# A six-stage decoder on eight cores: scores and their transposes in one ring of four PSUM banks

## The edit

The ring has four banks, and the transposes' own bank is gone. A group's transposes are written back into the bank that held its scores. The scores of a group therefore wait until the copy of the transposes of the group four before it has been made (a pair waits for that of its second group); before, they waited for the last reader of the scores three before, for both groups of a pair. The transposes of a group wait once, for all four exponentials; before, they waited for the copy of the previous group's transposes and then for the exponentials two by two. All four lists of steps have a new order; a number of steps change places by one or a few positions, and the filler matmuls at the end (warm) go from 1, 17, 2, 8, 4, 5, 1 to 3, 15, 2, 4, 9, 5, 1.

```diff
-S_BANKS = 3
+S_BANKS = 4
...
 ORDERS = {
     "PE": (
...
-        "h.oT0 j.kx i.PT0 i.S1 h.oT1 i.PV0 i.PT1 h.y j.kT i.PT2 i.S2 j.v i.PV1 i.PV2 j.xT i.PT3 i.S3 i.PT4 j.q "
-        "i.PV3 i.PV4 i.PT5 i.PO0 j.qT i.PT6 j.S0 i.PV5 i.PO1 i.PV6 i.PT7 j.S1 i.PV7 j.PT0 i.PO2 j.PV0 j.PT1 i.oT0 "
-        "j.S2 j.PT2 i.y j.PV1 j.PV2 j.PT3 j.S3 j.PT4 j.PV3 j.PT5 j.PO0 j.PV4 j.PT6 j.PV5 j.PT7 j.PO1 k.xqT j.PV6 "
-        "j.PV7 k.GV0 j.PO2 k.GV1 k.GV2 j.oT0 k.GV3 k.warm1 j.y k.warm17 l.xqT k.warm2 l.GV0 l.GV1 l.GV2 l.GV3 "
-        "k.warm8 k.hT0 k.warm4 k.hT1 k.y l.warm5 l.hT0 l.hT1 l.warm1 l.y"),
+        "h.oT1 j.kx i.PT0 h.y i.PT1 i.PT2 i.PV0 j.kT i.S2 i.PT3 i.PV1 i.PV2 j.v i.S3 j.xT i.PT4 i.PO0 j.q i.PT5 "
+        "i.PV3 i.PV4 i.PT6 i.PV5 j.qT i.PT7 i.PO1 j.S0 i.PV6 i.PV7 i.PO2 j.S1 j.PT0 j.PT1 i.oT0 j.PV0 j.S2 j.PV1 "
+        "j.PT2 j.PT3 i.y j.S3 j.PV2 j.PT4 j.PO0 j.PT5 j.PV3 j.PT6 j.PV4 j.PV5 j.PT7 j.PV6 k.xqT j.PO1 j.PV7 j.PO2 "
+        "k.GV0 k.GV1 k.GV2 j.oT0 k.warm3 j.y k.GV3 k.warm15 l.xqT k.warm2 l.GV0 l.GV1 l.GV2 l.GV3 k.warm4 k.hT0 "
+        "k.warm9 k.hT1 k.y l.warm5 l.hT0 l.hT1 l.warm1 l.y"),
...
-        pT_bank, pv_bank = bank[3], bank[4:6]
+        pv_bank = bank[4:6]
...
                 def S_latent(s, g, ph=ph):
...
-                    pe.wait_ge(*scores_read(ph, s, g - S_BANKS))
+                    pe.wait_ge(sem["pT_sb"], ph.at("pT_sb", s, g - S_BANKS))
...
                 def S_pair(s, p, ph=ph):
...
-                    for g in pair:
-                        if scores_read(ph, s, g - S_BANKS):
-                            pe.wait_ge(*scores_read(ph, s, g - S_BANKS))
+                    if ph.at("pT_sb", s, pair[1] - S_BANKS) > 0:
+                        pe.wait_ge(sem["pT_sb"], ph.at("pT_sb", s, pair[1] - S_BANKS))
...
                 def PT(s, g, ph=ph):
-                    if ph.at("pT_sb", s, g - 1) > 0:
-                        pe.wait_ge(sem["pT_sb"], ph.at("pT_sb", s, g - 1))
+                    pe.wait_ge(sem["p_exp"], ph.at("p_exp", s, HG * g + HG - 1))
                     for j in range(HG):
-                        if j % 2 == 0:
-                            pe.wait_ge(sem["p_exp"], ph.at("p_exp", s, HG * g + j + 1))
-                        mm = pe.transpose(pT_bank[:, j * T:(j + 1) * T], probs[:, g % 2, j, :], ident[:, :])
+                        mm = pe.transpose(s_bank(ph, s, g)[:, j * T:(j + 1) * T], probs[:, g % 2, j, :], ident[:, :])
                     mm.then_inc(sem["pT_ps"], 1)
...
                 def PT(s, g, ph=ph):
...
                     nc.scalar.copy(probsT[:, g % 2, :, :].rearrange("p h t -> p (h t)"),
-                                   pT_bank[:, :]).then_inc(sem["pT_sb"], 1)
+                                   s_bank(ph, s, g)[:, :]).then_inc(sem["pT_sb"], 1)
```

More of the change, by code:

```diff
@@ L86 @@
     "PE": (
[15 rows of a table removed]
-    "ACT": (
[13 rows of a table removed]
[15 rows of a table added]
+    "ACT": (
[13 rows of a table added]
     "DVE": (
[1 row of a table removed]
[1 row of a table added]
         "a.rec3 a.o2 a.o3 b.R1 b.M1 a.y a.stats a.aggr a.var a.xn b.R2 b.R3 b.M3 c.q b.rec0 b.o0 b.rec1 b.o1 c.R0 "
[4 rows of a table removed]
-        "e.aggr e.var e.xn f.W0 g.down g.norm f.W1 f.D0 g.Q0 g.Q1 f.A f.D1 g.R0 g.Q2 f.y f.stats f.aggr f.var g.Q3 "
[8 rows of a table removed]
-        "l.hscale0 l.hscale1 k.y k.stats l.round0 k.aggr l.round1 k.var k.xn l.y l.stats l.aggr l.var l.xn"),
[4 rows of a table added]
+        "e.var f.zT e.xn f.W0 g.down g.norm f.W1 f.D0 g.Q0 g.Q1 f.A f.D1 g.R0 g.Q2 f.y f.stats f.aggr f.var g.Q3 "
[8 rows of a table added]
+        "l.hscale1 k.y k.stats l.round0 k.aggr l.round1 k.var k.xn l.y l.stats l.aggr l.var l.xn"),
     "POOL": (
-        "a.K0 a.v a.K1 b.K0 c.kx b.K1 c.K0 a.var c.q c.K1 c.K2 d.kx c.K3 b.v d.K0 b.var d.q d.K1 c.qT d.qT d.K2 "
-        "d.K3 c.var e.xT d.var f.xT e.D0 e.D1 e.var g.down g.norm f.D0 g.Q0 f.D1 g.Q1 g.vl g.Q2 f.var g.Q3 h.down "
-        "h.norm h.Q0 h.Q1 h.Q2 h.Q3 i.kx h.vl g.var i.q i.K0 i.K1 i.K2 j.kx i.K3 i.qT j.K0 h.var j.qT j.K1 j.K2 j.q "
+        "a.K0 a.v a.K1 b.K0 b.v c.kx b.K1 c.K0 c.K1 a.var c.qT c.q c.K2 c.K3 d.kx d.K0 b.var d.qT d.K1 d.K2 d.K3 "
+        "d.q c.var e.xT d.var f.xT e.D0 e.D1 e.var g.down g.norm f.D0 g.Q0 f.D1 g.Q1 g.Q2 f.var g.vl g.Q3 h.down "
+        "h.norm h.Q0 h.vl h.Q1 h.Q2 i.kx h.Q3 g.var i.q i.K0 i.K1 i.K2 j.kx i.qT i.K3 h.var j.qT j.q j.K0 j.K1 j.K2 "
         "j.K3 i.var k.residual j.var k.var l.residual l.var"),
@@ L212, in s_bank @@
         return bank[slot(ph, s, g)]
[L214 to L226, removed]
     def v_of(s):
@@ L728, in H @@
                     else:
-                        pe.wait_ge(sem["p_exp"], phases[1].at("p_exp", NB - 1))
+                        pe.wait_ge(sem["pT_sb"], phases[1].at("pT_sb", NB - 1))
                     for f in range(4):
@@ L783, in GV @@
                         pe.wait_ge(wsum, WSUM_STEPS)
-                        pe.wait_ge(sem["p_exp"], cross1.at("p_exp", NB - 1))
                         pe.wait_ge(sem["pT_sb"], cross1.at("pT_sb", NB - 1))
```

## The computation

```python
x = layernorm(x + self_attn(x))          # units a, b: 16 heads, causal
x = layernorm(x + cross_attn(x, ctx))    # units c, d: 32 heads of 8
x = layernorm(x + lora_experts(x))       # units e, f
x = layernorm(x + latent_attn(x))        # units g, h: 16 heads, causal
x = layernorm(x + cross_attn(x, ctx))    # units i, j: 32 heads of 8
x = layernorm(x + bit_linear_ffn(x))     # units k, l

# inside an attention
logits = einsum('bqhd,bkhd->bhqk', q, k) * scale     # S
w = softmax(logits, axis=-1)                         # R, M, X
attn = einsum('bhqk,bkhd->bqhd', w, v)               # PT, PV, PO, rec, o
return attn.reshape(b, n, DIM) @ Wout + bout         # oT, y
```

## The kernel as it stood

| what | value |
|---|---|
| device time, median of 3 runs | 219.11 us (217.99 to 219.46) |
| profiled execution, its own time | 218.86 us |
| its span on the slowest core | 217.1 us (cores 213.2 to 217.1 us) |
| TensorE matmul busy | 192.8 us, 89% of the span |
| TensorE weight load busy | 140.1 us, 65% |
| VectorE busy | 151.1 us, 70% |
| ScalarE busy | 125.1 us, 58% |
| GpSimd busy | 63.7 us, 29% |
| chain of waits, by engine | TensorE 62%, VectorE 16%, issue 8%, ScalarE 5% |

### Its profile

How to read it: one execution, slowest core, us unless ns; L and a number is a source line. 1 busy time by engine, 2 the same in 40 slices (tenths; PEclk the granted TensorE clock), 3 DMA queues, 4 the chain that set the end, 5 groups by cost and what they waited for, 6 DMA issues and landing times.

```text
span 217.1 us, 4281 instructions; the slowest of 8 cores (213.2 to 217.1 us)
## 1 busy us (share of the span) xinstructions
PE 192.8 (89%) x1458; PEld 140.1 (65%) x1466; DVE 151.1 (70%) x392; ACT 125.1 (58%) x305; POOL 63.7 (29%) x91
## 2 busy tenths in 40 slices
PE   8689988999999999799979699999999889888881
PEld 8454555467655579588779489888756535457660
DVE  0186576684566836873777968885688798979984
ACT  2047766677787836436439464535384768870560
POOL 6031153360802003411338222452643600201011
PEclk9999999999999999999999889999999999999998
DMA  4759999960150049400000000000003300000001
GB/s 58 217 157 266 328 323 284 276 174 3 18 175 5 2 145 299 140 3 0 0 0 3 0 0 2 3 0 0 5 0 95 122 3 0 5 2 0 3 0 48
DMA packets 9365, 17.17 MB, mean 79 GB/s; under 512 B 4256, under 2 KB 6560, under 8 KB 8320
## 3 DMA queue, kind: packets, MB, share of 16 engines
q1 hardware_dynamic: 9344, 16.90, 26.7%
HBM read 16.63 MB, written 0.26 MB: 78 GB/s over the span
## 4 chain that ended last, share of the span: by engine, by line
PE 62%; DVE 16%; issue 8%; ACT 5%; DMA 3%; SPq 2%; POOL 2%; POOLq 0%; ACTq 0%; DVEq 0%
PE bank L600 9%; PE bank L590 9%; PE bank L673 6%; PE bank L628 4%; PE bank L555 4%; DVE kdiag L1098 4%; PE bank L766 3%; PE bank L733 3%; DMA w_self<-in_self_bqkv 3%; PE bank L618 2%; PE bank L691 2%; PE bank L744 2%; PE bank L735 2%; PE bank L686 2%; PE bank L651 2%
## 5 line engine op out<-in xcount | busy, mean ns | idle before, releaser
L1104 DVE TENSOR_REDUCE row_max<-bank 128x4 f32<-128x512 f32 x48 | 31.8, 686 | 11.5 <-PE bank L590 11.4
L888 ACT ACTIVATE probs<-bank,row_max 128x128 f32<-128x128 f32 x112 | 33.2, 375 | 5.4 <-DVE row_max L1104 5.3
L895 ACT COPY probsT<-bank 128x512 f32<-128x512 f32 x48 | 28.2, 588 | 10.1 <-PE bank L600 9.6
L600 PE MATMUL bank<-ident,probs 128*128 128x128 f32 x192 | 31.4, 284 | 1.8 <-ACT probsT L895 1.1
L600 PEld LDWEIGHTS bank<-ident,probs 128*128 128x128 f32 x192 | 21.6, 143 | 12.2 <-ACT probsT L895 6.3
L1444 POOL TENSOR_TENSOR rs<-var,minus_half 128x1 f32<-128x1 f32 x12 | 7.1, 589 | 68.0 <-DVE var L1188 68.0
L590 PE MATMUL bank<-kdiag,qkT 64*128 64x512 f32 x80 | 22.6, 639 | 0.6 <-POOL kdiag L1429 0.2
L479 PE MATMUL bank<-ones 128*128 128x128 f32 x124 | 17.4, 292 | 1.0 <-POOL ones L1375 1.0
L1429 POOL TENSOR_TENSOR kdiag<-qkT,cross_mask 128x512 f32<-128x512 f32 x16 | 16.4, 1040 | 6.1 <-ACT qkT L846 6.1
L479 PEld LDWEIGHTS bank<-ones 128*128 128x128 f32 x124 | 16.4, 207 | 1.8 <-POOL ones L1375 1.0
L1113 DVE TENSOR_TENSOR probs<-bank,row_max 128x512 f32<-128x512 f32 x20 | 13.7, 687 | 1.8 <-PE bank L600 0.8
(11 more groups left out here) (207 smaller groups left out, 397.4 us busy)
## 6 DMA issues: line engine op xcount, KB each, us to landing
raw<-in_lat_o SPq DMA_DIRECT2D x1, 2048.0 KB, 18.8
w_lora_w<-in_lora_w SPq DMA_DIRECT2D x1, 1280.0 KB, 20.7
raw<-in_lat_kv SPq DMA_DIRECT2D x1, 1024.0 KB, 10.5
w_lora_w<-in_lat_q SPq DMA_DIRECT2D x1, 1024.0 KB, 13.0
w_lora_w<-in_lora_w SPq DMA_DIRECT2D x1, 1024.0 KB, 6.0
raw<-in_bit_gate SPq DMA_DIRECT2D x1, 1024.0 KB, 5.8
raw<-in_bit_val SPq DMA_DIRECT2D x1, 1024.0 KB, 9.3
raw<-in_bit_out SPq DMA_DIRECT2D x1, 1024.0 KB, 11.9
```

Source lines behind the costliest of these rows:

```text
L600: mm = pe.transpose(pT_bank[:, j * T:(j + 1) * T], probs[:, g % 2, j, :], ident[:, :])
L888: nc.scalar.activation(probs[:, g % 2, j, :], s_bank(ph, s, g)[:, j * T:(j + 1) * T], ACT.Exp, bias=row_max[:, slot(ph, s, g), j:j + 1]).t ...
L895: nc.scalar.copy(probsT[:, g % 2, :, :].rearrange("p h t -> p (h t)"), pT_bank[:, :]).then_inc(sem["pT_sb"], 1)
L1104: V.tensor_reduce(row_max[:, slot(ph, s, g), :], s_bank(ph, s, g)[:, :].rearrange("p (h t) -> p h t", h=HG), AX_X, ALU.max, negate=True).t ...
```

## Timing with the edit

New time over old: 0.9667, so faster.

The changed kernel takes 211.4 us (median of 4 runs, 210.67 to 211.61) against 218.71 us before (217.99 to 219.46, 4 runs). The ratio is 0.9667, with a 95% interval of 0.9640 to 0.9694: 3.3% or 7.3 us faster. The forecast was 216.2 us with a range of 213.2 to 219.5 us, so the direction was right and the size less than half of what came.

The account below looks back on a forecast made before the run. TensorE was taken to bound the attentions, though not everywhere in the same way. Gains of about 1.2, 0.8 and 0.9 us, together 2.9 us off 219.1, gave 216.2 us, with a range of 213.2 to 219.5 us.

Parts of the forecast that it names:

- the mechanism: Second cross attention: copy and next transposes alternate (0.62, 0.67, 0.59 us) on one shared bank; the change removes that.
- 0.8 us there from earlier scores: Second cross attention: 0.8 of TensorE's 2.53 us idle goes, as earlier scores keep VectorE and ScalarE fed.
- 0.9 us for the self and latent attentions and the handovers: Self and latent attentions and handovers between units: a further 0.9 us gained, an estimate without a row of its own.
- waits for the copy, 1.7 us in all, of which 1.2 to go: TensorE waits that a copy ends: 1.1 + 0.6 = 1.7 us, of which about 1.2 expected to go.
- the first cross attention has 0.41 us to give: First cross attention: TensorE is busy 19.59 of 20.00 us, so it has only 0.41 us to give.
- the other side: Banks held until copied; ten groups' transposes start 0.29 us later, orders bring nothing: 222 us; slower by over 1%: 0.10.

## Looking back

### Why the prediction was right in direction and too small by more than half

**The main cause of the measured 7.3 us is the ring together with lists made for it; neither alone gains.** The ring with the old lists took 222.6 us, the new lists with the old banks 243.5 us, the kernel before 217.75 us beside them, and both together 211.4 us. From the end of the first unit to the end of the last, 4.8 us are gone on cores that nothing else disturbed (178.9 to 174.0 us). On the slowest core of the profiled executions another 2.5 us are gone: 1.1 us of a VectorE instruction that ran long beside one of GpSimd, and 1.5 us of granted clock. What the pair removes is best seen at the transposes on core 0: busy and idle time together they took TensorE 32.8 us before and 29.0 after, 3.8 of that core's 6.7 us, and the 6.3 us for which their weight loads had waited for the copy of the previous group's transposes fell to zero. Putting the wait for the copy back alone made the changed kernel 23.5 us slower, so its lists do rest on that freedom. They rest on the early scores too: with the scores' old wait put back alone it was 13.5 us slower. How the gain divides between the two freedoms stays open.

**Right: the mechanism.** The forecast said that copy and transposes alternate in the second cross attention because all groups share a bank, and that the ring ends this. In the chain of after, two copies stand back to back, and eight transposes run as one piece of 1.13 us. The two units of that attention gained 2.0 us, all of it in the second (12.05 to 9.84 us; the first became 0.2 us longer). The forecast had 0.8 us there from earlier scores, besides a share of the copy's waits that it did not place; whether the earlier scores gave 0.8 us no run shows. Its 0.9 us for the self and latent attentions and the handovers had no row behind it: they gave 0.6 and 0.7 us, besides the 1.1 us of the long VectorE instruction.

**Wrong, the mis-sized term: waits for the copy, 1.7 us in all, of which 1.2 to go.** That number was taken from the rows of matmuls. A transpose is a weight load and a matmul, and the wait stands in front of the weight load, while the matmuls issued earlier still count as busy. A transpose lasts 273 ns in its row, yet four of them take 0.44 us in the chain before the change, 110 ns from start to start:

```profile
21.45 0.44 PE bank L600 x4
```

So each counts as busy for some 160 ns after the next could have started, and that covers a good part of a wait. TensorE's transposes shrank by 3.8 us and its products with the values by 1.1 us (12.0 busy and 0.6 idle to 11.5 and 0.0), 4.9 us in all, where the term had 1.2 (how much of the 4.9 was waiting for copies alone is not separated); of the 3.8 us only 1.5 were idle time of the matmuls, and 2.3 us were gaps inside what read as busy. The rows of weight loads before the change, core 0 (total us, times, longest):

```profile
PEld bank L600 <- ACT probsT L895: 6.3, 10, 0.8
...
PEld bank L628 <- ACT probsT L895: 4.4, 8, 0.8
```

That is 10.7 us waiting for copies, six times the 1.7 us of the matmuls' rows, and more than the change could give, since other waits took part of their place. After the change, the line for the transposes is gone, that of the products with the values is 1.2 us, and scores wait 1.5 us for a copy, which they never did before. The Trainium skill, "TensorE: Matmul & The Clock Gate", section "Part 2: What happens when you issue a matmul", describes both halves: matmuls in a stream overlap their drain, and weight loads are a separate instruction that is pulled ahead. The trace agrees on the first, with 110 ns between starts against a duration of 273 ns.

**Wrong: the first cross attention has 0.41 us to give.** The forecast took 19.59 busy of 20.00 us as a bound. It gave 2.4 us (36.83 to 34.47 us for its two units). The same misreading stands behind it: in that stretch the weight loads were busy 12.87 us only. Over the whole span of core 0, TensorE's matmul busy time leaves 215.0 - 192.1 = 22.9 us idle before and 208.3 - 190.6 = 17.7 us after; the other 1.5 of the 6.7 us came out of time that read as busy.

**Right, but paid for by the lists: the other side.** The forecast's way to a slower kernel was that scores wait longer for their bank and transposes wait for all four exponentials, with 222 us. The ring with the old lists took 222.6 us, and the single wait alone, put into the kernel before, cost 2.35 us. That the two totals meet is partly luck: the forecast added 2.9 us to 219.1, the measured loss is 4.8 us on 217.75. The forecast named the loss only for the case that the new orders bring nothing; in fact they turn a loss of 4.8 us into a gain of 7.3.

**Missing: what the slowest core lost besides, to GpSimd and to the clock.** The first unit of the latent attention, g, took different times on different cores (from the end of f to the end of g): before the change, cores 4, 5 and 7 took 26.4 us, cores 0, 1 and 3 27.5 us and cores 2 and 6 29.0 us; after it all eight take 26.6. The step of 1.1 us is the VectorE instruction that lasted 1.51 us instead of 0.41 while one of GpSimd ran. The step of 1.5 us is the clock. TensorE in two stretches before, on core 6 and then on core 0:

```profile
115.00:125.00 10.00, 7.99 (x49) 7.00 (x49) 8.56 (x17) 6.57 (x12) 4.63 (x6) 0.91 0.01 2
125.00:135.00 10.00, 9.32 (x71) 8.80 (x71) 7.13 (x18) 5.84 (x19) 2.65 (x5) 0.91 0.00 1
```

```profile
115.00:125.00 10.00, 7.99 (x58) 7.35 (x58) 8.47 (x20) 7.31 (x19) 4.44 (x9) 1.00 0.01 2
125.00:135.00 10.00, 8.76 (x72) 8.12 (x72) 8.75 (x18) 4.50 (x13) 2.81 (x4) 1.00 0.00 1
```

The last but two number is the granted clock: 0.91 on average on core 6, a mix of its two levels, 1.2 and 2.4 GHz, and 1.00 on core 0. Ahead of the fall TensorE's matmuls had stood idle for 1.6 us, until the long VectorE instruction was done. Of the 88 core traces of all eleven kernels, 39 have that long instruction, and in 16 of these the clock falls between 119 and 129 us; in the 49 without it, never. Going together like this is no proof of a cause, and no run here isolates either loss. The forecast had no term for them. In the profiled executions they are 2.5 us of what the slowest core gained, so part of the 7.3 us is luck: the new lists happen to start the GpSimd instruction 0.25 us after the other, where it had been 0.10.

### What to carry to other kernels

Look for a wait of TensorE in the rows of its weight loads, not only in those of its matmuls: earlier matmuls still count as busy and cover the wait there (1.7 us in their rows, 10.7 in the weight loads', 4.9 us won), and a stage that reads as 98% busy can still give 2 us. When a fixed list of steps drives the engines, a change of the waits and a new list are one change: each alone here lost (4.8 and 25.8 us), both together gained 7.3. So a ring that frees a bank is not judged with the old lists in place, and lists are moved only with a measurement on the chip behind each step, since lists that were picked by replaying durations lost 4.4 us even for the kernel they started from. A moved step can also bring a VectorE and a GpSimd instruction together; look at the longest one of a kind, not only at the mean.

### What the runs showed that was not expected

Bank reuse has a price that the gain hides: to await all four exponentials at once cost 2.35 us (1.1 us on undisturbed cores) in a kernel where the transposes of two heads take only 0.22 us (2 x 110 ns). The size of the loss from unmatched lists was not expected either: one further wait per group of transposes, of which there are 48, for the copy of the previous group's, put 18.0 us of idle matmul time in front of 23 of them, 0.8 us each, more than the 595 ns of the copy that they wait for. And the same VectorE instruction of 128x256 elements took about 0.41 us by itself, 0.80 or 1.12 us when a GpSimd instruction of 0.72 or 1.04 us had started 0.07 us ahead of it, and 0.41 on some cores and 1.51 us on others when one started 0.10 us after it.
